# Routed units of a conditional layer moved ahead of its gates, and plain fp32 in place of split products

### What is the reference?

```python
x = x + L0_ffn(L0_cond(x, cond))     # recurrence over 32 steps, then 31 experts, top 3, and a shared one
x = x + L1_ffn(L1_cond(x, cond))

def L1_cond(c):                      # 4 experts and a shared one, hidden 512
    gates = top-2 softmax over means of c and of the condition       # one row of 4 for each batch element
    for e in range(4):
        y = gelu(c @ ew1[e] + eb1[e]) @ ew2[e] + eb2[e]
        out += gates[:, e] * mask[e] * y          # mask: expert 1 and 2 skip a third of the time steps
    return out + gelu(c @ sw1 + sb1) @ sw2 + sb2

def L1_ffn(x):                       # 8 experts, top 2, hidden 512
    p = softmax(x @ gate_w.T); top 2 of p
    y = sum over the two of p_e * (relu(x @ w1[e] + b1[e]) @ w2[e] + b2[e])
```

### What does the change do?

- Eight routed units stand ahead of the gates now: all four experts on group 3, three on group 0, expert 1 on group 1. They leave PSUM without their gate, into buffers (`late`), and are multiplied and added later (`own_late`). The points at which the groups are summed, transposed, averaged, gated and routed move along the list with them.
- For experts 0 and 4 the second layer is one plain fp32 matmul instead of three fp32r, with no high and low parts of its hidden blocks.
- The last ffn is plain fp32 in both layers: no split of its weights, rows or hidden blocks, and its bias is no longer a second half of the product. Its pieces are of 128 rows (8 fixed and 31 by table), worked in pairs, with eight weight buffers instead of two; each scatter alternates between the two output arrays and waits for the one two before it.
- The fills of the dispatch table are issued during the first ffn instead of the conditional layer.

The core of the diff (blank lines left out):

```diff
-UNITS = [(0, q, 0, C0) for q in ORDER]
-for _q in range(Q1):
-    UNITS += [(_e, _q) + columns(_e, _q) for _e in range(1, NC_) if columns(_e, _q)]
+NATIVE = (0, 4)
+PARTS = [e for e in range(NC_) if e not in NATIVE]
+NP = len(PARTS)
+SPARE = (0, NATIVE[-1])
+def routed(q, some=range(1, NC_)):
+    return [(e, q) + columns(e, q) for e in some if columns(e, q)]
+_a, _b, _c, _d = ORDER
+UNITS = [(0, _a, 0, C0)] + routed(_a) + [(0, _b, 0, C0)] + routed(_b) + [(0, _c, 0, C0)] + routed(_c, (1,))
+DEFER = [u for u in range(len(UNITS)) if UNITS[u][0]]
+UNITS += [(0, _d, 0, C0)]
+FIRST_GATED = len(UNITS)
+UNITS += routed(_c, range(2, NC_)) + routed(_d)
 UNITS[-2:] = [u[:2] + half for half in ((0, C0 // 2), (C0 // 2, C0)) for u in UNITS[-2:]]
 NU = len(UNITS)
-GROUPS = [(4 * q, 4, max(u for u in range(NU) if UNITS[u][1] == q)) for q in range(Q1 - 1)]
-GROUPS += [(TILES - 4, 2, NU - 3), (TILES - 2, 2, NU - 1)]
+GROUPS = [(4 * _a, 4), (4 * _b, 4), (4 * _c, 4), (4 * _d, 2), (4 * _d + 2, 2)]
 NG = len(GROUPS)
-ENDS = [g[2] for g in GROUPS]
+LAST_OF = [max(u for u in DEFER if UNITS[u][1] == q) for q in (_a, _b, _c)] + [NU - 3, NU - 1]
+SUM_AT, BACK_AT, ADD_AT = (14, 28, 38), (18, 32, 42), (16, 30, 40)
+MEAN_AT, AGG_AT, GATE_AT, EXP_AT, GATE2_AT, TURN_AT = 41, 48, 47, 50, 49, 54
+TOK_OUT = (46, 49, 52, 55)
+GATED_AT = dict(zip((56, 57, 58, 60, 61, 62, 64, 65), DEFER))
...
 def cast_by_vector(u, f):
-    return f == FC - 1 and u % 2 == 0
+    return f == FC - 1 and u % 2 == 0 and UNITS[u][0] not in NATIVE
...
+        def plain(n):
+            return UNITS[n // FC][0] in NATIVE
+        def late(u):
+            k = DEFER.index(u)
+            return late_a[:, k, :] if k < 5 else (late_b[:], late_c[:], late_d[:])[k - 5]
...
-            def wf_load(k):
-                e, layer = k // 2, k % 2
-                dst = (rawf_a, rawf_b)[k % WR // 2][:, k % 2, :]
-                if layer == 0:
-                    sp.dma_start(dst, fw1[e]).then_inc(s_yst[k % WR], 16)
-                else:
-                    sp.dma_start(dst.rearrange("p (c f) -> p c f", f=P),
-                                 fw2[e].rearrange("(c p) f -> p c f", p=P)).then_inc(s_yst[k % WR], 16)
-            sp.wait_ge(s_y, 4 * FC)
-            for k in range(WR):
-                wf_load(k)
             for q in range(Q1):
                 sp.wait_ge(s_xte, q + 1)
                 for s in range(2):
                     sp.dma_start(out_v[s, :, 4 * q:4 * q + 4, :],
                                  xtok[64 * s:64 * s + 64, q % 2, :, :]).then_inc(s_base[q % 2], 16)
-            for k in range(2):
-                sp.wait_ge(s_base[k], 64)
+            sp.wait_ge(s_y, FC * FIRST_GATED)
+            sp.dma_start(wf1[:], fw1.rearrange("e k f -> k e f")).then_inc(s_w0, 16)
+            for e in range(EF):
+                sp.dma_start(wf2[:, e, :, :], fw2[e].rearrange("(c p) f -> p c f", p=P)).then_inc(s_w0b, 16)
...
+            for h in range(NTAU):
+                pool.wait_ge(s_yev, h + 1)
+                if h == 0:
                     for k in range(2):
                         pool.wait_ge(s_base[k], 64)
-                if t == 1:
+                if h == 1:
                     pool.wait_ge(s_base2, 16 * 8)
-                if t >= 2:
-                    added(pool, t - 2)
-                for a in range(2):
-                    G.indirect_dma_start(
-                        out=(out_rows, out2)[t % 2],
-                        out_offset=bass.IndirectOffsetOnAxis(ap=xrow(t)[:, a, D:D + 1].bitcast(U32), axis=0),
-                        in_=ysb[:, t % 3, a, :], in_offset=None, bounds_check=NT - 1, oob_is_err=False,
-                        compute_op=ALU.add).then_inc(s_sa[t % 2], 16)
+                if h >= 2:
+                    added(pool, h - 2)
+                G.indirect_dma_start(
+                    out=(out_rows, out2)[h % 2],
+                    out_offset=bass.IndirectOffsetOnAxis(ap=xrow(h // 2)[:, h % 2, D:D + 1].bitcast(U32), axis=0),
+                    in_=ysb[:, h // 2 % 3, h % 2, :], in_offset=None, bounds_check=NT - 1, oob_is_err=False,
+                    compute_op=ALU.add).then_inc(s_sa[h % 2], 16)
...
+            def fills(k):
+                if k == 0:
+                    act.wait_ge(s_away, 1)
+                act.dma_start(disp_k[k], empty9[:].rearrange("p s c -> p (s c)")).then_inc(s_fill, 16)
             for n in range(N_ITEMS0):
                 item0(n)
+                if n < J0:
+                    fills(2 * n)
+                    fills(2 * n + 1)
...
+                    if n >= 4 and plain(n - 4):
+                        act.wait_ge(s_y, n - 3)
+                    elif n >= 4:
+                        act.wait_ge(s_lo, N_PARTS[n - 4])
                     A.activation(hid[:, n % 4, lo:hi], src, ACT.Gelu_apprx_tanh, bias=bias).then_inc(s_hid, 1)
-                    if not cast_by_vector(u, f):
+                    if not plain(n) and not cast_by_vector(u, f):
...
+            def own_late(u):
+                e, q, a, b = UNITS[u]
+                got = late(u)[:, a:b]
+                by_time = got.rearrange("p (t b) -> p t b", b=B)
+                link(V.tensor_tensor(by_time, by_time, gc_T[:, e - 1, :].unsqueeze(1).broadcast_to([P, (b - a) // B, B]),
+                                     ALU.mult))
+                add = V.tensor_tensor(c_f[:, q * C0 + a:q * C0 + b], c_f[:, q * C0 + a:q * C0 + b], got, ALU.add)
+                if u in LAST_OF:
+                    add.then_inc(s_c, 1)
+                else:
+                    link(add)
...
+                if plain(n):
+                    pe.wait_ge(s_hid, n + 1)
+                    pe.wait_ge(s_wc2, 16 * NC_)
+                    M.matmul(bank(y_bank(u))[:, a:b], rawc2[:, e, 1, f * P:(f + 1) * P], hid[:, n % 4, a:b],
+                             start=f == 0, stop=f == FC - 1, skip_group_check=True).then_inc(s_y, 1)
+                    return
+                pe.wait_ge(s_lo, N_PARTS[n])
                 mm3(bank(y_bank(u))[:, a:b], (wc2[:, e, 0, f * P:(f + 1) * P], wc2[:, e, 1, f * P:(f + 1) * P]),
...
             def first(t):
                 pe.wait_ge(s_xlo, NT0 + t + 1)
-                if t < STATIC:
-                    pe.wait_ge(s_wfl, 2 * t + 1)
-                else:
-                    pe.wait_ge(s_w1d[(t - STATIC) % 2], 32 * ((t - STATIC) // 2 + 1))
-                for h in range(2):
-                    if t >= 2:
-                        pe.wait_ge((s_ra, s_rb)[h], t - 1)
-                    for f in (2 * h, 2 * h + 1):
-                        wts = wf1[:, t, :, :] if t < STATIC else w1d[:, (t - STATIC) % 2, :, :]
-                        op = mm3(bank(2 + 2 * (t % 2) + h)[:, TS * (f % 2):TS * (f % 2) + TS],
-                                 (wts[:, 0, f * P:(f + 1) * P], wts[:, 1, f * P:(f + 1) * P]),
-                                 (xs_hl[:, t % 3, 0, :], xs_hl[:, t % 3, 1, :]))
-                    op.then_inc(s_m1, 1)
+                pe.wait_ge(s_w0, 48 + 16)
+                for _, h in two(t):
+                    if h >= STATIC:
+                        j = h - STATIC
+                        pe.wait_ge(s_w1d[j % W1], 32 * (j // W1 + 1))
+                for f in range(FC):
+                    if t >= 2 and f % 2 == 0:
+                        pe.wait_ge((s_ra, s_rb)[f // 2], t - 1)
+                    for a, h in two(t):
+                        wts = wf1[:, h, :] if h < STATIC else w1d[:, (h - STATIC) % W1, :]
+                        op = M.matmul(first_at(t, f, a), wts[:, f * P:(f + 1) * P],
+                                      xs1[:, t % 3, a * TS:(a + 1) * TS], start=True, stop=True, skip_group_check=True)
+                    if f % 2:
+                        op.then_inc(s_m1, 1)
             def out_of(t):
-                if t >= STATIC:
-                    j = t - STATIC
-                    e = bass.ds(expert_of[j], 1)
-                else:
-                    e = slice(t, t + 1)
-                pe.wait_ge(s_wfl, 2 * min(t, STATIC - 1) + 2)
-                pe.wait_ge(s_hl, t + 1)
-                for a in range(2):
+                pe.wait_ge(s_w0b, 48 + 16 * EF)
+                for a, h in two(t):
+                    e = slice(h, h + 1) if h < STATIC else bass.ds(expert_of[h - STATIC], 1)
                     if t >= 1:
                         pe.wait_ge(s_yev, 2 * (t - 1) + a + 1)
-                    o = bank(6 + a)
                     for f in range(FC):
-                        s = slice(a * P, (a + 1) * P)
-                        w = wf2[:, e, f, :, :].rearrange("p o a b -> p (o a b)")
-                        M.matmul(o[:, 0:2 * P], split_at(t, f, True)[:, s], w, start=f == 0, stop=False,
-                                 skip_group_check=True)
-                        op = M.matmul(o[:, 0:P], split_at(t, f, False)[:, s], w[:, 0:P], start=False,
-                                      stop=f == FC - 1, skip_group_check=True)
+                        if a == 0 and f % 2 == 0:
```

(151 more changed lines are left out.)

300 lines of the change are left out of this document (105 added, 195 removed).

### What did one profiled run look like?

How to read it: one execution, slowest core, us unless ns; L and a number is a source line. 1 busy time by engine, 2 the same in 40 slices (tenths; PEclk the granted TensorE clock), 3 DMA queues, 4 the chain that set the end, 5 groups by cost and what they waited for, 6 DMA issues and landing times.

```text
span 471.7 us, 7346 instructions
## 1 busy us (share of the span) xinstructions
PE 373.0 (79%) x2133; PEld 297.6 (63%) x2133; DVE 306.4 (65%) x850; ACT 253.7 (54%) x609; POOL 260.7 (55%) x281
## 2 busy tenths in 40 slices
PE   8997988999998670166397999999766999888730
PEld 7995343444897560055285898878625999888730
DVE  1669777555675340443765799999886887777622
ACT  2333242885564360043176879877435998787620
POOL 7178717788777707777000014351760588788770
PEclk9997699999998785575788999999957999999995
DMA  4770144962655321111079924221127855676516
GB/s 110 194 213 22 47 183 127 323 234 69 198 162 140 106 74 48 50 47 50 6 312 347 327 56 138 68 76 40 46 74 206 222 99 112 161 169 160 116 54 215
DMA packets 59245, 63.70 MB, mean 135 GB/s; under 512 B 10885, under 2 KB 48326, under 8 KB 58310
## 3 DMA queue, kind: packets, MB, share of 16 engines
q1 hardware_dynamic: 45126, 40.97, 28.8%
q0 software_dynamic: 10912, 11.05, 11.8%
q10 hardware_dynamic: 3168, 11.22, 6.2%
HBM read 32.54 MB, written 23.68 MB: 119 GB/s over the span
## 4 chain that ended last, share of the span: by engine, by line
PE 59%; DVE 20%; issue 9%; DMA 5%; POOL 4%; ACT 2%; DVEq 0%; POOLq 0%; ACTq 0%
PE ps L1710 8%; PE ps L1711 7%; PE ps L1712 7%; PE ps L1837 6%; PE ps L1848 6%; PE ps L2107 5%; DVE hid_lo L1488 3%; PE ps L1915 3%; PE ps L1927 2%; PE ps L2109 2%; PE ps L1809 2%; DVE ygat L1352 2%; POOL xr_b L837 2%; PE ps L1807 1%; PE ps L1900 1%
## 5 line engine op out<-in xcount | busy, mean ns | idle before, releaser
L1030 ACT ACTIVATE hid<-ps,cols 128x512 f32<-128x512 f32 (+3 forms) x84 | 52.1, 621 | 32.2 <-PE ps L1712 29.5
L1488 DVE TENSOR_TENSOR hid_lo<-hid,hid_hi 128x512 fp32r<-128x512 f32 (+3 forms) x84 | 48.9, 599 | 25.8 <-ACT hid_hi L1034 24.9
L866 POOL DMA_INDIRECT disp<-stage,idx x32 | 34.0, 1064 | 43.7 <-DVE idx L1562 35.5
L848 POOL DMA_INDIRECT ygat<-yd,idxy x36 | 36.8, 1022 | 21.5 <-DMA yd<-yr 10.8
L1034 ACT ACTIVATE hid_hi<-ps,cols 128x512 fp32r<-128x512 f32 (+3 forms) x73 | 45.3, 620 | 0.0
L947 ACT ACTIVATE hid<-ps,cols 128x512 f32<-128x512 f32 x35 | 23.9, 686 | 30.3 <-PE ps L1837 15.3
L837 POOL DMA_INDIRECT xr_a<-hd,invx x24 | 28.3, 1180 | 20.5 <-DVE invx L1294 13.5
L1837 PE MATMUL ps<-h_f,raw 128*128 128x512 f32 x70 | 39.2, 647 | 0.0
L1710 PE MATMUL ps<-in_hi,wc 128*128 128x512 f32 (+3 forms) x84 | 33.2, 395 | 7.0 <-DVE in_lo L1417 7.0
L907 POOL DMA_INDIRECT out_dram<-ysb,xrow_a x16 | 25.2, 1572 | 23.5 <-DVE ysb L1676 18.3
L1848 PE MATMUL ps<-yg,raw 128*128 128x512 f32 x62 | 31.6, 597 | 2.8 <-DVE yg L1334 2.8
(11 more groups left out here) (325 smaller groups left out, 1155.2 us busy)
## 6 DMA issues: line engine op xcount, KB each, us to landing
disp<-empty ACTq DMA_DIRECT2D x16, 616.5 KB, 4.7
g0a<-gt_d SPq DMA_DIRECT2D x6, 1280.0 KB, 6.8
w1d<-wf SPq DMA_DIRECT2D x15, 512.0 KB
yd<-yr SPq DMA_DIRECT2D x33, 128.0 KB, 1.8
xrow_a<-disp SPq DMA_DIRECT2D x16, 137.0 KB, 3.3
rawf_a<-in_L_ffn_w_dram SPq DMA_DIRECT2D x8, 256.0 KB, 3.0
rawf_b<-in_L_ffn_w_dram SPq DMA_DIRECT2D x8, 256.0 KB, 3.8
raw<-in_L_ffn_We_dram SPq DMA_DIRECT2D x2, 960.0 KB, 7.3
```

The source lines that it names most:

```text
L848: G.indirect_dma_start(out=ygat[:, i, k, :], out_offset=None, in_=yd, in_offset=bass.IndirectOffsetOnAxis(ap=idxy[:, i, k:k + 1].bitcast(U ...
L1030: A.activation(hid[:, n % 4, lo:hi], src, ACT.Gelu_apprx_tanh, bias=bias).then_inc(s_hid, 1)
L1488: V.tensor_tensor(hid_lo[:, n % RING, a:b], hid[:, n % 4, a:b], hid_hi[:, n % RING, a:b].bitcast(F32), ALU.subtract).then_inc(s_lo, 1)
```

### What were the times without the change?

| | before |
|---|---|
| median of 3 runs | 473.01 us (466.64 to 473.09) |
| the profiled execution | 473.64 us, span 471.7 us, mean TensorE clock 0.89 |
| TensorE busy | 373.0 us (79%) |
| VectorE busy | 306.4 us (65%) |
| ScalarE busy | 253.7 us (54%) |
| GpSimd busy | 260.7 us (55%) |
| recurrence and dense part of the first ffn | 0 to about 121 us |
| sparse part of the first ffn | to 171 us |
| conditional layer, first to last unit | 171 to about 338 us |
| last ffn, start of the first to start of the last scatter | 368.4 to 457.7 us |

### What was expected?

A chain of waits, not an engine, bounds the kernel between the first ffn's sparse part and the last ffn; later VectorE is nearly full. 473 - 53 (35, 12, 6) + 5 (2, 3) = 425 us, range 404 to 446.

### Faster or slower?

The kernel now needs 5.0% less time.

| | before | after |
|---|---|---|
| median | 470.14 us (466.02 to 473.98, 10 runs) | 449.78 us (442.52 to 456.37, 10 runs) |
| ratio of after to before | | 0.950, 95% interval 0.943 to 0.958 |
| span of the profiled execution | 471.7 us | 447.3 us |

The kernel is 5% faster. The forecast was 425 us, 404 to 446: the direction was right, the gain less than half of the 48 us forecast. Slow runs stand in the medians but not in the ratios: without them the changed kernel has a median of 448.0 us, and the profiled execution of before (473.64 us) is a slow one, so 3 to 4 of the 24.4 us between the two traces may not be the change's.

A forecast was written before the change was run, and what follows sets the result against it.

The forecast's parts named there:

- fills: Sparse part of the first ffn: the moved dispatch-table fills meet its gathers, 3 us lost.
- hole: Conditional layer, TensorE idle between waiting token groups: eight routed units, about 40 us of work, fill it; 35 us gained.
- VectorE work: Conditional layer, later full stretch: fewer low parts and ten early weight splits gone, against late results; 12 us gained.
- six weight splits: Between the tables and the last ffn: six weight splits go, 6 us gained.
- last ffn, to the end: Last ffn: two scatters in flight instead of four set the pace, 90 us for 39 scatters; 2 us lost.
- The strongest way to no gain: Scatters land in 6 us, last ffn 123 us; VectorE gives back 10 us: 468 us. Within 2% had chance 0.04.

### Why the direction was right and the size wrong

**The main cause.** The kernel went from 470.1 to 449.8 us because eight routed units now fill the time in which TensorE waited for gathered token groups. With the old order of units alone put back it took 478.2 us, and with split products in both orders the order alone takes 472.0 to 447.0 us: 25 to 28 us are the order's. TensorE's busy time from 196 to 260 us rose from 41.9 to 61.4 us, and its granted clock from 0.74 to 0.98. The gain stayed at 20 us where 48 were forecast because three steps of the prediction failed, two of them on queues behind the conditional layer:

| stretch | forecast, us | between the two traces, us |
|---|---|---|
| sparse part of the first ffn | +3 (fills) | -2.5 |
| conditional layer, to the last logits | -47 (hole 35, VectorE work 12) | -37.0 |
| to the last dispatch scatter | 0 (not counted) | +9.0 |
| to the first result scatter | -6 (six weight splits) | -4.2 |
| last ffn, to the end | +2 | +10.3 |
| sum | -48 | -24.4 |

**The hole, counted as 35 us: right.** Measured from the landing of the last result store of the sparse part to the last copy of logits, the new order takes 31.5 us off the conditional layer with split products for all experts (162.9 to 131.3) and 38.9 with plain fp32 for two of them (169.2 to 130.3). The estimate took what lies in the hole at full clock, 40 us, and left 5 for what stays idle. The clock did come: a pass of 512 columns took 0.43 us before, at a granted clock of 0.50, which is the 1.2 GHz level (218 to 222 us, behind idle stretches), and 0.23 us at a granted clock of 1.00 once TensorE had work without a break (206 to 208 us). The Trainium skill says in "TensorE: Matmul & The Clock Gate", section "Part 1: The HAM clock gate (the "warmup" mystery)", that the throttled clock is the default and that activity releases it; these rows agree.

**First failed step: plain fp32 for two experts, counted with the weight splits as 12 us of VectorE work; 5 came, and plain fp32 had at most 1 of them.** The prediction read one window in which VectorE was busy 19.28 of 20 us and took VectorE for the bound. The same row had TensorE at 19.79 of 20 us. Both engines were full, and what left VectorE put more on TensorE: at full clock a plain product of 512 columns holds it 0.86 us, three split ones 3 x 0.21 to 0.23, 0.64 to 0.69 us. VectorE was relieved by even more than forecast (36 of the 84 low parts went, worth 21.7 us; the forecast had 32 and 18 us), and it won nothing: in the old order, putting the split products back took the time down, from 478.2 to 472.0 us; in the new order it made no difference that can be measured (447.0 and 449.8 us, ratios to before of 0.952 and 0.950; 1.0 us of the conditional layer in the traces). What is left of the 12 us is 4.0: by so much is the conditional layer shorter than before when the order and the split products are both the old ones. That is the weight splits that left VectorE, or the fills that moved; no run parts the two.

**The six weight splits ahead of the last ffn, counted as 6 us: 4.2.** That is what the stretch from the last dispatch scatter to the first result scatter lost, 17.8 to 13.7 us. The splits were not alone in that stretch.

**Second failed step: the dispatch scatters queue up, counted as nothing; 9.0 us.** The 32 scatters of the dispatch table take GpSimd 1.27 us each, 41 us in all. Before, they stood in three series of 8, 8 and 16 with some 10 us idle between them, since the logits of the first and the last group were 62 us apart. Now they are 33 us apart, less than the scatters need: these run back to back from 279.8 to 321 us, and from the last logits to the last scatter it is 18.0 us instead of 9.0. With 8 of the 32 left out that came down to 11.6 us and the median to 442.8 us (intervals overlap). The time won ahead of a serial queue was partly spent waiting in it.

**Third failed step: the last ffn, counted as 2 us lost; 10.3 were, 8.9 up to its last scatter and 1.4 behind it.** The prediction had a pace and no queue. Its pace was right in size, (4.3 + 0.3) / 2 = 2.3 us for a scatter where the trace has 2.28, and right in kind: with four arrays and four scatters in flight it fell to 1.94 us and the kernel took 435.1 us. That the number hit is partly luck, since 4.3 us was one landing at the end of the trace before, and the changed kernel's chain has landings from 3.26 to 5.93 us. The Trainium skill says in "DMA: Bandwidth & Descriptors", section "Rules for kernel authors", that an accumulating DMA has to wait for the semaphore of an earlier one on the same bytes; no run here tried it without that wait, and by that rule two arrays and pieces of 128 rows with different experts leave room for two. What was missed is a hole: 14.4 us between the second and the third result scatter, 12.1 more than an interval. It lies on the chain of waits. SyncE issues eight bias stores (5.2 us), eight pairs of weight and bias loads (10.4 us) and two sets of register loads (1.1 and 2.6 us) ahead of the first rows whose expert is read at run time. TensorE waits 11.3 us for them at the fifth pair, and the second pair's results stand behind that wait in its program. The eight weight buffers that the change brought are what put eight pairs there: with two buffers, before, two pairs stood ahead of such rows (366.28 to 368.98 us), and no later result scatter waited more than 1.4 us. No run has the new last ffn with fewer buffers. With these rows loaded first this hole went away, the median fell to 444.2 us (the intervals overlap), and another hole of 9.1 us opened where the ninth weight load was late behind row and register loads.

**The fills, counted as 3 us lost: not seen.** The last result store of the sparse part landed at 172.8 us, for 175.4 before, and at 170.3 to 173.1 us in every run with the moved fills: never later than before. Before has one trace, so how much of that is chance stays open.

**The strongest way to no gain, 468 us by slow landings and late results on VectorE: did not happen.** Scatters paced at 2.28 us, not the 3.15 that it needed, and VectorE was busy 50.1 of the 87 us from 168 to 255.

### What carries over to other kernels?

Before you move work off a full engine, read the whole row of the window: if a second engine is as full, the price on that one decides. When a hole early in a chain is filled, look at every serial queue behind it (scatters on GpSimd, issues on SyncE) and ask whether its work used to be spread over the time that is about to vanish. For a queue of DMA issues count the issue time of everything ahead of the first transfer that a later stage needs, not only the transfers' own times.

### What did the runs show of the hardware that I had not expected?

- Issuing is a cost of its own on SyncE: a weight load (256 KB) and a bias load (2 KB) with a run-time address took some 0.5 us each and with the gaps 1.3 us of its queue together (eight pairs in 10.4 us), a bias store 0.65 us. Thirty-one such pairs are 40 us of queue, as an estimate from these eight. Loading the tables into registers came on top: 1.1 us for 8 values, 1.9 for 23, 2.6 for 31.
- A result scatter occupied GpSimd 1.55 us, with 0.30 us before the next even when nothing was waited for: 1.85 us is the shortest interval there was, close to the 1.94 us reached with four in flight. A dispatch scatter took 0.97 us and the same 0.30.
- Plain fp32 costs TensorE more than three split products at either clock: 0.86 us for 0.64 to 0.69 at full clock and 1.71 us for 3 x 0.43, 1.28 us, at the low one. In the old order the last dispatch scatter came 7.9 us later with it (350.58 for 342.69), 1.6 of them already ahead of the conditional layer; 32 items at 0.17 to 0.22 us are 5 to 7 us.
